# Row chunks of 2 MB in four slots instead of 1 MB in six, in a graph convolution on eight cores

## The chip, the cores and the metric

One Trainium2 chip; the same program runs on all 8 of its cores, each with its own slice of the work, without any exchange between cores. The metric is the device time of the slowest core in microseconds (us), the median of several runs. For the kernel before it is 835.62 us (834.63 to 835.73, three runs).

Each core has TensorE (PE; PEld is its weight load), VectorE (DVE), ScalarE (ACT), GpSimd (POOL) and SyncE (SP), which here issues every DMA. SBUF is the memory on the core; one tensor in it has 128 partitions.

## The reference, cut to what matters

```python
h = jnp.maximum(_layernorm(x, axis=-1), 0.0)            # x: 8192 x 256
adj_hat = adj + jnp.eye(adj.shape[0], dtype=adj.dtype)  # adj: 8192 x 8192, float32
d = 1.0 / jnp.sqrt(adj_hat.sum(axis=1))
norm_adj = d[:, None] * adj_hat * d[None, :]
return x + (norm_adj @ h) @ W.T + b                     # W: 256 x 256
```

The row sums of `adj_hat` need every row of `adj` in full. The product needs, on the core that makes output rows r, the rows r of `adj`, and `d` of all 8192 rows. No core tells another its sums, so each core reads all of `adj` once: 256 MB of float32.

## The kernel before, in words

The 8192 rows are cut into 64 tiles of 128. A core owns 8 tiles (1024 output rows), which come last in its own order; the other 56 are the loop `for tile in range(FT)` that every engine runs.

**Rows and columns.** The host hands over `adj_rows` (56 tiles of 128 whole rows, each row padded by 64 elements) for the row sums, and `adj_cols` (the core's own rows of `adj`, turned, in pairs of tiles) for the product. A tile of `adj_rows` is 4 MB. Line 29 gives the width of a chunk, 2048 columns: a tile comes in four chunks of 1 MB, and one chunk is 8 KB in each of 128 partitions. Only the last two chunks of the last tile are cut smaller (`LAST_PIECES`: 1024, 1024, and 1024, 640, 384 columns). Chunks go round through `CHUNK_SLOTS = 6` buffers. A pair of `adj_cols` (1 MB) goes into one of 8 buffers `t_tiles`, or for the core's own tiles into `t_own`.

**Order of the transfers.** SP issues all in one queue, in program order (lines 231 to 250). Before a chunk it waits until the chunk that had the slot is summed (line 238). Behind the fourth chunk of an even tile come that tile's pairs of `adj_cols`, none, one or two; every eighth tile one of `x`.

**Summing.** A chunk's number n decides who sums it: DVE takes even n with one TENSOR_REDUCE over the columns (line 413), ACT takes odd n with an ACTIVATE that writes the chunk back to its place and adds it up on the way (line 348). Each gives one column of `parts`. When both counts are reached, DVE adds the parts of the tile to `total` (line 458), POOL takes the power -0.5 (`root`, line 336), and DVE refines it and makes `scale` (lines 419, 421, 434). DVE starts the next tile's chunks only behind this.

**POOL** normalises `x` pair by pair (lines 287 to 298), and on odd tiles adds the pairs of `adj_cols` to `lane_sums` (lines 311, 312), which gives the sums of the core's own rows. These stand in its order ahead of the `root` of the same tile. On tiles 17, 19, 21 and 23 it also has one of the core's own pairs to normalise.

**PE.** For the first 52 tiles (`LATE = 52`) ACT scales the normalised features (`dh`, line 380, a ring of `DH_SLOTS = 4`) and PE multiplies them with the columns (line 475). The core's own 8 tiles follow two at a time behind tiles 46 to 49. For the last four tiles the order of the two products is exchanged: `g_late` (features times W) is made ahead, DVE scales it (`dg`, line 429), and PE adds its product, block by block of the 8 own tiles, straight into the output (line 534). Behind tile 54's come those of `weighted(1)` (line 521), and then those of tile 55, the last. DVE adds the residual block by block (line 465), and SP stores it in five DMAs.

Of the kernel before, what the change touches and what calls it, by code (L numbers as in the profile page):

```python
# [25 lines left out]
LN_EPS = 1e-5  # L26

CHUNK = 2048
LAST_PIECES = [(CHUNK // 2, CHUNK // 2), (CHUNK // 2, CHUNK * 5 // 16, CHUNK * 3 // 16)]  # L30
WIDTHS = [[CHUNK] * (N // CHUNK)] * (FT - 1) + [[CHUNK] * (N // CHUNK - 2) + [w for s in LAST_PIECES for w in s]]
CHUNKS = [(tile, sum(w[:i]), width) for tile, w in enumerate(WIDTHS) for i, width in enumerate(w)]
FIRST_CHUNK = [sum(map(len, WIDTHS[:tile])) for tile in range(FT + 1)]
CHUNK_SLOTS = 6
PIECES_AT = FIRST_CHUNK[FT] - sum(map(len, LAST_PIECES))
PIECE_PLACES = [(PIECES_AT + s, sum(widths[:i])) for s, widths in enumerate(LAST_PIECES) for i in range(len(widths))]
PARTS = max(map(len, WIDTHS)) + 1
# [2 lines left out]
GROUP = OT  # L40
GROUP_PAIRS = GROUP // 2
X_SLOTS = 2
DH_SLOTS = 4
NORM_AHEAD = 3

# [33 lines left out]
def gnn_kernel(nc, x_rows, adj_rows, adj_cols, w_t, bias, out_rows):  # L80
# [3 lines left out]
    with ExitStack() as ctx:  # L84
        def sb(name, shape):
            return ctx.enter_context(nc.sbuf_tensor(name, shape, f32))
# [16 lines left out]
        ident = sb("ident", [P, P])  # L103
        ones = sb("ones", [P, 1])
        minus_half = sb("minus_half", [P, OT])
        stats = sb("stats", [P, TILES, 6])
        meanvar = sb("meanvar", [P, TILES, 2])
        var_eps = sb("var_eps", [P, TILES])
        rstd = sb("rstd", [P, TILES])
        newton = sb("newton", [P, OT])  # L110
        parts = sb("parts", [P, FT, PARTS])
        total = sb("total", [P, FT])
        root = sb("root", [P, FT])
        newton_row = sb("newton_row", [P, FT])
# [2 lines left out]
        own_d = sb("own_d", [P, OT])  # L117
        own_scale = sb("own_scale", [P, OT])

        h_turned = sb("h_turned", [P, FT - LATE, F])  # L120
        g_late = sb("g_late", [P, FT - LATE, F])
        dg = sb("dg", [P, 2, F])

        m_t = x_ring[(FT // GROUP) % X_SLOTS][:, :, :].rearrange("p a f -> p (a f)").rearrange(
# [53 lines left out]
        def x_of(pair):  # L179

            group, i = divmod(pair, GROUP_PAIRS)
            return (x_own if pair >= PAIRS else x_ring[group % X_SLOTS]), 2 * i
# [9 lines left out]
        def chunk_of(n):  # L192

            at, first = PIECE_PLACES[n - PIECES_AT] if n >= PIECES_AT else (n, 0)
            return chunk[at % CHUNK_SLOTS][:, first:first + CHUNKS[n][2]]

        def landed(n):

            if n >= PIECES_AT:
                return piece_in[n - PIECES_AT], 16  # L200
            return chunk_in[n % CHUNK_SLOTS], 16 * (n // CHUNK_SLOTS + 1)

        block = ctx.enter_context(nc.Block())

        @block.sync
        def _(sp):
            def cols_of(pair):
                return adj_cols[pair][:, 0:2 * OWN].rearrange("p (a n) -> p a n", a=2)

            def load_x(group):  # L210
                if group * GROUP_PAIRS >= PAIRS:
                    sp.dma_start(x_own[:, :, :], x_rows[group]).then_inc(x_own_in, 16)
                    return
                if group >= X_SLOTS:

                    sp.wait_ge(dh_ready, GROUP * (group - X_SLOTS + 1))
                sp.dma_start(x_ring[group % X_SLOTS][:, :, :], x_rows[group]).then_inc(x_in[group % X_SLOTS], 16)

            def load_t(pair):
                if pair >= PAIRS:  # L220
                    k = pair - PAIRS
                    sp.dma_start(t_own[:, 2 * k:2 * k + 2, :], cols_of(pair)).then_inc(own_in[k], 16)
                    return
                before = pair - T_SLOTS
                if before >= 0:

                    sp.wait_ge(t_added, T_ORDER.index(before) + 1)
                    sp.wait_ge(tile_done, 2 * before + 2)
                sp.dma_start(t_tiles[pair % T_SLOTS][:, :, :], cols_of(pair)).then_inc(t_in[pair % T_SLOTS], 16)

            load_x(0)
            sp.dma_start(wt[:, :, :], w_t).then_inc(wt_in, 16)
            sp.dma_start(bias_row[0:1, :], bias).then_inc(bias_in, 16)
            for n, (tile, first, width) in enumerate(CHUNKS):
                if n >= CHUNK_SLOTS:

                    before = (PIECE_PLACES[n - PIECES_AT][0] if n >= PIECES_AT else n) - CHUNK_SLOTS
                    sp.wait_ge(act_summed if before % 2 else dve_summed, before // 2 + 1)
                sp.dma_start(chunk_of(n), adj_rows[tile, :, first:first + width]  # L239
                             ).then_inc(landed(n)[0], 16)  # L240

                if n != FIRST_CHUNK[tile] + 3:
                    continue
                if tile % 2 == 0:
                    for pair in T_LOADS[tile // 2]:
                        load_t(pair)
                if tile % GROUP == 1 and tile + GROUP < FT:
                    load_x(tile // GROUP + 1)
                if tile == GROUP + 3:
                    load_x(TILES // GROUP - 1)  # L250

            for first, behind in STORES:
                sp.wait_ge(result_ready, behind)
                sp.dma_start(out_rows[:, first:behind, :], x_own[:, first:behind, :]).then_inc(out_stored, 16)
            sp.wait_ge(out_stored, 16 * len(STORES))

        @block.gpsimd
        def _(pool):
# [20 lines left out]
            pool.memset(minus_half[:, :], -0.5)  # L279
            pool.memset(ones[:, :], 1.0)  # L280
            pool.memset(ones_row[0:1, :], 1.0)
            pool.memset(parts[:, 0:FT - 1, len(WIDTHS[0])], 1.0)
            pool.memset(parts[:, FT - 1, len(WIDTHS[-1]):len(WIDTHS[-1]) + 1], 1.0)
            pool.memset(lane_sums[:, :], 0.0).then_inc(consts_ready, 1)
            pool.wait_ge(consts_ready, 1)

# [53 lines left out]
        def _(act):  # L340
            def sum_chunks(tile, which):
                for i in which:
                    n = FIRST_CHUNK[tile] + i
                    if n % 2 == 0:
                        continue
                    act.wait_ge(*landed(n))
                    rows = chunk_of(n)
                    nc.scalar.activation(rows, rows, ACT.Copy,  # L348
                                         accum_out=parts[:, tile, i:i + 1]).then_inc(act_summed, 1)

            act.wait_ge(bias_spread, 1)
            nc.scalar.copy(bias_all[:, :], bias_ps).then_inc(bias_ready, 1)
            for tile in range(FT):
                chunks = list(range(len(WIDTHS[tile])))
                sum_chunks(tile, chunks[:2])
                if tile == OWN_SUMS_AT + 2:
                    act.wait_ge(own_scale_ready, 1)
                    act.wait_ge(h_ready, NORM_ORDER.index(TILES // 2 - 1) + 1)
# [9 lines left out]
                if tile == LATE:  # L368
# [2 lines left out]
                    for k in range(IH):  # L371
                        last = nc.scalar.copy(m_t[:, 0, BANK * k:BANK * k + BANK], m_ps[:, k, :])
                    last.then_inc(m_by_act, 1)
                sum_chunks(tile, chunks[2:])
                if tile < LATE:
                    act.wait_ge(scale_ready, tile + 1)
                    if tile >= DH_SLOTS:
# [13 lines left out]
        def _(dve):  # L391
            def statistics(pair):
                group, _ = divmod(pair, GROUP_PAIRS)
                x, i = x_of(pair)
                if pair >= PAIRS:
                    dve.wait_ge(x_own_in, 16)
                else:
                    dve.wait_ge(x_in[group % X_SLOTS], 16 * (group // X_SLOTS + 1))
                for k in range(2):
                    last = nc.vector.bn_stats(stats[:, 2 * pair + k, :], x[:, i + k, :])  # L400
                last.then_inc(stats_step, 1)
                dve.wait_ge(stats_step, NORM_ORDER.index(pair) + 1)
                for k in range(2):
                    last = nc.vector.bn_aggr(meanvar[:, 2 * pair + k, :], stats[:, 2 * pair + k, :])  # L404
                last.then_inc(stats_ready, 1)

            def sum_chunks(tile, which):
                for i in which:
                    n = FIRST_CHUNK[tile] + i
                    if n % 2:  # L410
                        continue
                    dve.wait_ge(*landed(n))
                    nc.vector.tensor_reduce(parts[:, tile, i:i + 1], chunk_of(n), AX, ALU.add).then_inc(dve_summed, 1)  # L413

            def scale_of(tile):

# [22 lines left out]
                statistics(pair)  # L439
            for tile in range(FT):  # L440
                chunks = list(range(len(WIDTHS[tile])))
                sum_chunks(tile, chunks[:2])
                for pair in NORMS.get(tile, []):
                    statistics(pair)
                if tile == LATE:

                    dve.wait_ge(tile_done, LATE)
                    for k in range(IH):
                        last = nc.vector.tensor_copy(m_t[:, 1, BANK * k:BANK * k + BANK], m_ps[:, IH + k, :])
                    last.then_inc(m_by_dve, 1)  # L450
                sum_chunks(tile, chunks[2:])
                if tile == OWN_SUMS_AT + 1:
                    dve.wait_ge(own_summed, 1)
                    nc.vector.tensor_copy(own_total[:, :], own_sums_ps).then_inc(own_total_ready, 1)

                dve.wait_ge(dve_summed, (FIRST_CHUNK[tile + 1] + 1) // 2)
                dve.wait_ge(act_summed, FIRST_CHUNK[tile + 1] // 2)
                nc.vector.tensor_reduce(total[:, tile:tile + 1], parts[:, tile, 0:len(chunks) + 1], AX,  # L458
                                        ALU.add).then_inc(total_ready, 1)
                scale_of(tile)  # L460

# [113 lines left out]
```

## Time and profile before

| what | us |
|---|---|
| median of three runs | 835.62 |
| the profiled execution | 843.42 |
| its span, first to last instruction, slowest core (core 7) | 841.3 |
| spans of the eight cores | 838.7 to 841.3 |
| PE busy in the span | 357.2 (42%) |
| DVE busy | 336.7 (40%) |
| POOL busy | 320.8 (38%) |
| ACT busy | 258.7 (31%) |
| DMA packets of the main queue, share of 16 engines' span | 98.2% |
| share of the chain that ended last: DMA of `chunk<-adj_rows` | 85% |

Busy time is what an engine spent in its own instructions. A DMA is carried out by 16 DMA engines, which each take a sixteenth of it; the DMA share of a stretch is their mean busy share, and GB/s is what they moved. The chain that ended last is followed from the last instruction back to what released it, and so on. No compute engine is busy for half of the span, while the DMA engines have next to no idle time.

### The profile page before, as it was taken

The numbers are of one execution on the slowest core, as the hardware profiler recorded it, in microseconds if no ns is written. First come the engines' busy times: TensorE is split into PE (matmuls) and PEld (weight loads), VectorE is DVE, ScalarE is ACT, GpSimd is POOL, SyncE is SP. The second block draws the span as 40 slices with busy tenths as digits, with TensorE's granted clock in tenths as the row PEclk, the third lists the DMA queues.
The fourth block names the chain that finished last, engine by engine and source line by source line (L and its number), as shares of the span: only waits on it lengthen the run. The fifth ranks groups of instructions, "written<-read, shape, count | busy, mean of one in ns | idle before, by whom it ended". The sixth has DMA issues, their size and how long they took to land.

```text
span 841.3 us, 2989 instructions; the slowest of 8 cores (838.7 to 841.3 us)
## 1 busy us (share of the span) xinstructions
PE 357.2 (42%) x618; PEld 155.8 (19%) x618; DVE 336.7 (40%) x477; ACT 258.7 (31%) x296; POOL 320.8 (38%) x403
## 2 busy tenths in 40 slices
PE   0253253333324322524334343435343345798646
PEld 0121021111111100101111111112111112333435
DVE  3334234234244333444334433334443344443545
ACT  1323223322332232233223333323332234433432
POOL 5544554542634375475642244134223422220000
PEclk9966756666766867757866786666667666799967
DMA  8999999999999999999999999999999999999994
GB/s 258 342 339 333 339 336 339 337 334 338 344 331 340 333 336 341 326 344 337 339 328 342 340 340 338 333 333 337 337 337 337 342 335 335 333 337 340 336 339 168
DMA packets 39332, 278.34 MB, mean 331 GB/s; under 512 B 4369, under 2 KB 4754, under 8 KB 5778
## 3 DMA queue, kind: packets, MB, share of 16 engines
q1 hardware_dynamic: 39314, 278.15, 98.2%
q14 instruction: 13, 0.11, 0.0%
q8 instruction: 5, 0.08, 0.0%
HBM read 277.09 MB, written 1.05 MB: 331 GB/s over the span
## 4 chain that ended last, share of the span: by engine, by line
DMA 85%; ACT 5%; issue 5%; POOL 2%; DVE 2%; PE 1%; SPq 0%; POOLq 0%; DVEq 0%
DMA chunk<-adj_rows 85%; ACT chunk L348 5%; DVE parts L413 1%; POOL lane_sums L312 1%; POOL lane_sums L311 1%; PE banks L534 1%; SPq L239 0%; POOL h_own L296 0%; POOL root L336 0%; DVE newton_row L419 0%; POOL rstd L270 0%; DVE stats L400 0%; POOLq L84 0%; DVE scale L434 0%; DVE newton_row L421 0%
## 5 line engine op out<-in xcount | busy, mean ns | idle before, releaser
L475 PE MATMUL banks<-t_tiles,dh 128*128 128x512 f32 x416 | 293.1, 870 | 453.3 <-ACT dh L380 453.3
L413 DVE TENSOR_REDUCE parts<-chunk 128x1 f32<-128x2048 f32 (+1 forms) x114 | 256.4, 2249 | 257.5 <-DMA chunk<-adj_rows 257.3
L348 ACT ACTIVATE chunk<-chunk 128x2048 f32<-128x2048 f32 (+1 forms) x113 | 213.7, 1891 | 440.2 <-DMA chunk<-adj_rows 440.2
L475 PEld LDWEIGHTS banks<-t_tiles,dh 128*128 128x128 f32 x416 | 114.4, 289 | 630.6 <-issue 620.6
L336 POOL TENSOR_TENSOR root<-total,minus_half 128x1 f32<-128x1 f32 x56 | 31.0, 554 | 327.3 <-DVE total L458 327.0
L458 DVE TENSOR_REDUCE total<-parts 128x1 f32<-128x5 f32 (+1 forms) x56 | 8.9, 158 | 157.6 <-ACT chunk L348 157.5
L311 POOL TENSOR_TENSOR lane_sums<-lane_sums,t_tiles 128x1024 f32<-128x1024 f32 x28 | 65.6, 2342 | 4.5 <-DMA t_tiles<-adj_cols 4.0
L312 POOL TENSOR_TENSOR lane_sums<-lane_sums,t_tiles 128x1024 f32<-128x1024 f32 x28 | 65.6, 2344 | 2.2
L296 POOL TENSOR_SCALAR x_ring<-x_ring,meanvar 128x256 f32<-128x256 f32 x56 | 63.7, 1146 | 2.9
L291 POOL TENSOR_SCALAR var_eps<-meanvar 128x2 f32<-128x2 f32 x32 | 7.3, 228 | 149.8 <-DVE meanvar L404 149.6
L380 ACT ACTIVATE dh<-x_ring,scale 128x256 f32<-128x256 f32 x52 | 26.4, 508 | 121.9 <-DVE scale L434 121.9
L419 DVE TENSOR_SCALAR newton_row<-root,total 128x1 f32<-128x1 f32 x56 | 15.3, 273 | 68.4 <-POOL root L336 68.4
L534 PE MATMUL banks<-dg,t_tiles 128*128 128x256 f32 x64 | 21.4, 508 | 16.5 <-DVE dg L429 16.5
L475 PE MATMUL banks<-t_own,h_own 128*128 128x512 f32 x64 | 28.1, 592 | 0.0
L400 DVE BATCH_NORM_STATS2 stats<-x_ring 128x6 f32<-128x256 f32 x56 | 20.8, 413 | 8.0 <-DMA x_ring<-x_rows 8.0
L270 POOL TENSOR_TENSOR rstd<-var_eps,minus_half 128x2 f32<-128x2 f32 x32 | 22.9, 715 | 2.7
L348 ACT ACTIVATION_READ_ACCUMULATOR chunk<-chunk 128x1 f32 x113 | 21.1, 186 | 0.0
L534 PEld LDWEIGHTS banks<-dg,t_tiles 128*128 128x128 f32 x64 | 16.4, 262 | 21.5 <-issue 18.2
L475 PEld LDWEIGHTS banks<-t_own,h_own 128*128 128x128 f32 x64 | 12.2, 190 | 15.3 <-issue 15.3
L434 DVE TENSOR_SCALAR scale<-root,newton_row,rstd 128x1 f32<-128x1 f32 x52 | 14.2, 273 | 1.9
L311 POOL TENSOR_TENSOR lane_sums<-lane_sums,t_own 128x1024 f32<-128x1024 f32 x4 | 9.4, 2352 | 0.3
L312 POOL TENSOR_TENSOR lane_sums<-lane_sums,t_own 128x1024 f32<-128x1024 f32 x4 | 9.4, 2349 | 0.3
(47 smaller groups left out, 110.8 us busy)
## 6 DMA issues: line engine op xcount, KB each, us to landing
chunk<-adj_rows SPq DMA_DIRECT2D x222, 1024.0 KB, 19.6
t_tiles<-adj_cols SPq DMA_DIRECT2D x28, 1024.0 KB, 20.0
x_ring<-x_rows SPq DMA_DIRECT2D x7, 1024.0 KB, 22.7
t_own<-adj_cols SPq DMA_DIRECT2D x4, 1024.0 KB, 22.1
chunk<-adj_rows SPq DMA_DIRECT2D x3, 512.0 KB, 15.5
x_own<-x_rows SPq DMA_DIRECT2D x1, 1024.0 KB, 25.5
out_rows<-x_own SPq DMA_DIRECT2D x3, 256.0 KB, 2.3
chunk<-adj_rows SPq DMA_DIRECT2D x1, 320.0 KB, 16.0
```

The source lines that it names most:

```text
L270: step(pool.tensor_tensor(out, v, minus_half[:, 0:n], ALU.pow))
L296: last = pool.tensor_scalar(h_of(tile), x[:, i + k, :], meanvar[:, tile, 0:1], 0.0, ALU.subtract, ALU.max)
L311: step(pool.tensor_tensor(lane_sums[:, :], lane_sums[:, :], t_of(2 * pair), ALU.add))
L312: pool.tensor_tensor(lane_sums[:, :], lane_sums[:, :], t_of(2 * pair + 1), ALU.add).then_inc(t_added, 1)
L336: pool.tensor_tensor(root[:, tile:tile + 1], total[:, tile:tile + 1], minus_half[:, 0:1], ALU.pow).then_inc(root_ready, 1)
L348: nc.scalar.activation(rows, rows, ACT.Copy, accum_out=parts[:, tile, i:i + 1]).then_inc(act_summed, 1)
L380: nc.scalar.activation(dh[:, tile % DH_SLOTS, :], h_of(tile), ACT.Copy, scale=scale[:, tile:tile + 1]).then_inc(dh_ready, 1)
L400: last = nc.vector.bn_stats(stats[:, 2 * pair + k, :], x[:, i + k, :])
L413: nc.vector.tensor_reduce(parts[:, tile, i:i + 1], chunk_of(n), AX, ALU.add).then_inc(dve_summed, 1)
L419: nc.vector.tensor_scalar(n, y, y, s, ALU.mult, ALU.mult).then_inc(newton_step, 1)
L475: last = nc.tensor.matmul(m_ps[:, IH * f + k, :], features[:, P * f:P * f + P], t_of(tile)[:, BANK * k:BANK * k + BANK], start=start, stop ...
L534: last = nc.tensor.matmul(out_ps[:, k, :], t_of(tile)[:, P * k:P * k + P], dg[:, tile % 2, :], start=False, stop=tile == FT - 1, skip_grou ...
```

## The change

A chunk becomes 4096 columns, 2 MB, 16 KB in each partition; a tile has two of them, and there are four slots. Even n are still DVE's and odd n ACT's, so that DVE sums the first half of each tile and ACT the second. The last half of the last tile is cut into 2048, 1024, 640 and 384 columns, which lie in one slot. The pairs of `adj_cols` are issued behind the second chunk of a tile, as before behind its last.

Six slots of 8 KB a partition were 48 KB, four of 16 KB are 64 KB. For the room, the statistics of `x` get two places that are used in turn, `dh` has three slots, and the three late buffers (`h_turned`, `g_late`, `dg`) lie in `t_own`, whose content was read for the last time behind tile 49; the first of them is written on tile 51.

```diff
-CHUNK = 2048
-LAST_PIECES = [(CHUNK // 2, CHUNK // 2), (CHUNK // 2, CHUNK * 5 // 16, CHUNK * 3 // 16)]
-WIDTHS = [[CHUNK] * (N // CHUNK)] * (FT - 1) + [[CHUNK] * (N // CHUNK - 2) + [w for s in LAST_PIECES for w in s]]
+CHUNK = 4096
+LAST_PIECES = [(CHUNK // 2, CHUNK // 4, CHUNK * 5 // 32, CHUNK * 3 // 32)]
+WIDTHS = [[CHUNK] * (N // CHUNK)] * (FT - 1) + [[CHUNK] * (N // CHUNK - 1) + [w for s in LAST_PIECES for w in s]]
-CHUNK_SLOTS = 6
+CHUNK_SLOTS = 4
-DH_SLOTS = 4
+DH_SLOTS = 3
...
-        stats = sb("stats", [P, TILES, 6])
+        stats = sb("stats", [P, 2, 2, 6])
...
-        h_turned = sb("h_turned", [P, FT - LATE, F])
-        g_late = sb("g_late", [P, FT - LATE, F])
-        dg = sb("dg", [P, 2, F])
+        spare = t_own[:, :, :].rearrange("p a n -> p (a n)")
+        h_turned = spare[:, 0:1024].rearrange("p (a f) -> p a f", a=FT - LATE)
+        g_late = spare[:, 1024:2048].rearrange("p (a f) -> p a f", a=FT - LATE)
+        dg = spare[:, 2048:2048 + 2 * F].rearrange("p (a f) -> p a f", a=2)
...
-                if n != FIRST_CHUNK[tile] + 3:
+                if n != FIRST_CHUNK[tile] + 1:
                     continue
...
-                sum_chunks(tile, chunks[:2])
+                sum_chunks(tile, chunks[:1])
...
-                sum_chunks(tile, chunks[2:])
+                sum_chunks(tile, chunks[1:])
```

The last two pairs of lines stand in ACT's loop and in DVE's alike: what each does in the middle of a tile now stands between the first chunk and the rest.

**SP, some tiles in the middle.** The DMAs of four tiles and of what is loaded between them, before and then after; `chunk<-adj_rows` is a row chunk, `t_tiles<-adj_cols` a pair of columns, `x_ring<-x_rows` eight tiles of `x`.

```order
L239 DMA chunk<-adj_rows 128x2048 x8
L229 DMA t_tiles<-adj_cols 128x2048 x2
L239 DMA chunk<-adj_rows 128x2048 x4
L217 DMA x_ring<-x_rows 128x2048
L239 DMA chunk<-adj_rows 128x2048 x4
```

```order
L245 DMA chunk<-adj_rows 128x4096 x4
L235 DMA t_tiles<-adj_cols 128x2048 x2
L245 DMA chunk<-adj_rows 128x4096 x2
L223 DMA x_ring<-x_rows 128x2048
L245 DMA chunk<-adj_rows 128x4096 x2
```

The order of the bytes is the same; half as many row DMAs, each of twice the width, carry them.

**DVE, an odd tile on which one of the core's own pairs has its statistics.** From the tile's first chunk to its `scale`, before and then after; `parts<-chunk` sums a chunk, `stats<-x_own` and `meanvar<-stats` are what POOL's normalising waits for, `total<-parts` adds up the tile.

```order
L413 TENSOR_REDUCE parts<-chunk 128x1
L400 BN_STATS stats<-x_own 128x6 x2
L404 BN_AGGR meanvar<-stats 128x2 x2
L413 TENSOR_REDUCE parts<-chunk 128x1
L458 TENSOR_REDUCE total<-parts 128x1
L419 TENSOR_SCALAR newton_row<-root,total 128x1
L421 TENSOR_SCALAR newton_row<-newton_row 128x1
L434 TENSOR_SCALAR scale<-root,newton_row,rstd 128x1
```

```order
L421 TENSOR_REDUCE parts<-chunk 128x1
L408 BN_STATS stats<-x_own 128x6 x2
L412 BN_AGGR meanvar<-stats 128x2 x2
L467 TENSOR_REDUCE total<-parts 128x1
L428 TENSOR_SCALAR newton_row<-root,total 128x1
L430 TENSOR_SCALAR newton_row<-newton_row 128x1
L443 TENSOR_SCALAR scale<-root,newton_row,rstd 128x1
```

The statistics now stand behind a sum of 4096 columns instead of 2048, and DVE's second sum of the tile is gone.

**ACT, the end.** From the copies for the exchange of the two products (`x_ring<-banks`, tile 52) to its last sum, before and then after.

```order
L348 ACTIVATE chunk,parts<-chunk 128x2048
L372 COPY x_ring<-banks 128x512 x2
L348 ACTIVATE chunk,parts<-chunk 128x2048 x6
L348 ACTIVATE chunk,parts<-chunk 128x1024
L348 ACTIVATE chunk,parts<-chunk 128x640
```

```order
L379 COPY x_ring<-banks 128x512 x2
L355 ACTIVATE chunk,parts<-chunk 128x4096 x3
L355 ACTIVATE chunk,parts<-chunk 128x2048
L355 ACTIVATE chunk,parts<-chunk 128x640
```

ACT's last sum of tiles 52, 53 and 54 is one of 4096 columns instead of one of 2048; of the last tile it has 2048 and 640 columns instead of 2048, 1024 and 640.

## Rows read from the trace of the kernel before

**Rows 1.** The page: the span in 40 equal slices, packets, and the main DMA queue

```profile
DMA  8999999999999999999999999999999999999994
GB/s 258 342 339 333 339 336 339 337 334 338 344 331 340 333 336 341 326 344 337 339 328 342 340 340 338 333 333 337 337 337 337 342 335 335 333 337 340 336 339 168
DMA packets 39332, 278.34 MB, mean 331 GB/s; under 512 B 4369, under 2 KB 4754, under 8 KB 5778
q1 hardware_dynamic: 39314, 278.15, 98.2%
```

**Rows 2.** The page's DMA issues: count, KB each, median us from issue to landing

```profile
chunk<-adj_rows SPq DMA_DIRECT2D x222, 1024.0 KB, 19.6
```

**Rows 3.** Waits of SP's queue: us in total, times, longest

```profile
SPq L239 <- DVE parts L413: 462.6, 109, 9.9
SPq L239 <- ACT chunk L348: 244.5, 104, 3.4
```

**Rows 4.** Windows, core 7: us, busy by engine, PEclk, DMA share, GB/s

```profile
42.00:420.00 378.00, 136.81 (x192) 53.31 (x192) 142.71 (x204) 106.92 (x119) 187.30 (x204) 0.68 1.00 337
420.00:800.00 380.00, 189.58 (x344) 81.57 (x345) 160.65 (x218) 129.60 (x153) 108.14 (x148) 0.73 1.00 337
...
820.00:824.00 4.00, 1.10 (x3) 0.95 (x4) 2.25 (x5) 0.92 (x2) 0.55 (x1) 0.50 0.99 290
824.00:826.00 2.00, 2.00 (x6) 1.57 (x5) 0.95 (x1) 0.57 (x1) 0.00 (x0) 0.50 0.94 328
826.00:828.00 2.00, 2.00 (x8) 1.68 (x7) 0.29 (x1) 1.43 (x2) 0.00 (x0) 0.74 0.63 240
828.00:830.00 2.00, 2.00 (x9) 1.69 (x8) 0.93 (x1) 1.03 (x2) 0.00 (x0) 0.81 0.30 113
830.00:832.00 2.00, 2.00 (x10) 1.68 (x9) 1.72 (x2) 0.95 (x4) 0.00 (x0) 0.81 0.06 21
```

**Rows 5.** The same window on the cores with the most and the least GB/s

```profile
820.00:824.00 4.00, 1.46 (x4) 1.22 (x5) 2.60 (x5) 0.57 (x2) 0.55 (x1) 0.50 0.98 319
...
820.00:824.00 4.00, 1.86 (x5) 1.53 (x6) 3.00 (x5) 0.16 (x2) 0.55 (x1) 0.50 0.94 282
```

**Rows 6.** Groups by line and shape: busy us, mean ns of one

```profile
L413 DVE TENSOR_REDUCE parts<-chunk 128x1 f32<-128x2048 f32 x111 | 253.4, 2283 | 253.4 <-DMA chunk<-adj_rows 253.2
L348 ACT ACTIVATE chunk<-chunk 128x2048 f32<-128x2048 f32 x111 | 211.9, 1909 | 437.8 <-DMA chunk<-adj_rows 437.8
...
L413 DVE TENSOR_REDUCE parts<-chunk 128x1 f32<-128x1024 f32 x2 | 2.4, 1219 | 4.0 <-DMA chunk<-adj_rows 4.0
L348 ACT ACTIVATE chunk<-chunk 128x1024 f32<-128x1024 f32 x1 | 1.1, 1057 | 1.5 <-DMA chunk<-adj_rows 1.5
```

**Rows 7.** Timeline of DVE's longest hold: start us, us, [idle before <-releaser]

```profile
324.74 0.74 DVE L400 BATCH_NORM_STATS2 stats<-x_own 128x6 f32<-128x256 f32 x2
...
340.01 0.56 POOL L336 TENSOR_TENSOR root<-total,minus_half 128x1 f32<-128x1 f32 x1
340.61 0.27 DVE L419 TENSOR_SCALAR newton_row<-root,total 128x1 f32<-128x1 f32 x1 [6.56 <-POOL root L336]
...
341.11 0.27 DVE L434 TENSOR_SCALAR scale<-root,newton_row,rstd 128x1 f32<-128x1 f32 x1
```

**Rows 8.** Timeline of the last 25 us: ACT, DVE and PE

```profile
818.92 1.91 ACT L348 ACTIVATE chunk<-chunk 128x2048 f32<-128x2048 f32 x1 [4.29 <-DMA chunk<-adj_rows]
...
822.90 5.82 PE L534 MATMUL banks<-dg,t_tiles 128*128 128x256 f32 x16 [5.79 <-DVE dg L429]
...
828.55 4.38 PE L521 MATMUL banks<-wt,x_ring 128*128 128x256 f32 x16
...
833.41 0.41 DVE L429 TENSOR_SCALAR dg<-g_late,root,newton_row 128x256 f32<-128x256 f32 x1
...
833.97 4.46 PE L534 MATMUL banks<-dg,t_tiles 128*128 128x256 f32 x16 [1.04 <-DVE dg L429]
```

More of the change, by code:

```diff
@@ L110, in gnn_kernel @@
         newton = sb("newton", [P, OT])
-        parts = sb("parts", [P, FT, PARTS])
+        parts = sb("parts", [P, (FT - 1) * (len(WIDTHS[0]) + 1) + PARTS])
         total = sb("total", [P, FT])
@@ L195, in chunk_of, with part_of @@
             return chunk[at % CHUNK_SLOTS][:, first:first + CHUNKS[n][2]]
+        def part_of(tile, i, count=1):
+            at = (len(WIDTHS[0]) + 1) * tile + i
+            return parts[:, at:at + count]
         def landed(n):
@@ L281, in _ @@
             pool.memset(ones_row[0:1, :], 1.0)
-            pool.memset(parts[:, 0:FT - 1, len(WIDTHS[0])], 1.0)
-            pool.memset(parts[:, FT - 1, len(WIDTHS[-1]):len(WIDTHS[-1]) + 1], 1.0)
+            whole = len(WIDTHS[0]) + 1
+            pool.memset(parts[:, 0:whole * (FT - 1)].rearrange("p (t i) -> p t i", i=whole)[:, :, whole - 1], 1.0)
+            pool.memset(part_of(FT - 1, len(WIDTHS[-1])), 1.0)
             pool.memset(lane_sums[:, :], 0.0).then_inc(consts_ready, 1)
@@ L348, in sum_chunks @@
                     nc.scalar.activation(rows, rows, ACT.Copy,
-                                         accum_out=parts[:, tile, i:i + 1]).then_inc(act_summed, 1)
+                                         accum_out=part_of(tile, i)).then_inc(act_summed, 1)
             act.wait_ge(bias_spread, 1)
@@ L393, in statistics @@
                 group, _ = divmod(pair, GROUP_PAIRS)
+                step = NORM_ORDER.index(pair)
                 x, i = x_of(pair)
@@ L399, in statistics @@
                 for k in range(2):
-                    last = nc.vector.bn_stats(stats[:, 2 * pair + k, :], x[:, i + k, :])
+                    last = nc.vector.bn_stats(stats[:, step % 2, k, :], x[:, i + k, :])
                 last.then_inc(stats_step, 1)
-                dve.wait_ge(stats_step, NORM_ORDER.index(pair) + 1)
+                dve.wait_ge(stats_step, step + 1)
                 for k in range(2):
-                    last = nc.vector.bn_aggr(meanvar[:, 2 * pair + k, :], stats[:, 2 * pair + k, :])
+                    last = nc.vector.bn_aggr(meanvar[:, 2 * pair + k, :], stats[:, step % 2, k, :])
                 last.then_inc(stats_ready, 1)
@@ L412, in sum_chunks @@
                     dve.wait_ge(*landed(n))
-                    nc.vector.tensor_reduce(parts[:, tile, i:i + 1], chunk_of(n), AX, ALU.add).then_inc(dve_summed, 1)
+                    nc.vector.tensor_reduce(part_of(tile, i), chunk_of(n), AX,
+                                            ALU.add).then_inc(dve_summed, 1)
             def scale_of(tile):
@@ L441, in _ @@
                 chunks = list(range(len(WIDTHS[tile])))
-                sum_chunks(tile, chunks[:2])
+                sum_chunks(tile, chunks[:1])
                 for pair in NORMS.get(tile, []):
@@ L450, in _ @@
                     last.then_inc(m_by_dve, 1)
-                sum_chunks(tile, chunks[2:])
+                sum_chunks(tile, chunks[1:])
                 if tile == OWN_SUMS_AT + 1:
@@ L457, in _ @@
                 dve.wait_ge(act_summed, FIRST_CHUNK[tile + 1] // 2)
-                nc.vector.tensor_reduce(total[:, tile:tile + 1], parts[:, tile, 0:len(chunks) + 1], AX,
+                nc.vector.tensor_reduce(total[:, tile:tile + 1], part_of(tile, 0, len(chunks) + 1), AX,
                                         ALU.add).then_inc(total_ready, 1)
```

## The prediction

> **What bounds the kernel now.** I began with the slices of the page [rows 1]: from the second slice to the last but one the 16 DMA engines are busy in nine tenths or more, moving 326 to 344 GB/s. Exact windows say 1.00 of the engines and 337 GB/s in both halves of the loop [rows 4], whether PE, DVE and POOL have much or little to do beside it. The DMA queue is never empty: a chunk is issued 19.6 us before it lands [rows 2], six times the 3.11 us (1.049 MB at 337 GB/s) that its own bytes take, and SP's long waits [rows 3] are only for a free slot, behind full queues. So the span is the bytes at the rate, between a few us of start and a tail.
>
> Two readings of the same 337 GB/s are possible, and the change separates them. Either the memory gives no more, or each DMA engine loses something at every packet and would go faster with larger ones. A packet is one partition's run of a DMA: of 39332 packets 5778 are under 8 KB [rows 1], the remaining 33554 are, but for a few, the 128 packets of each of the 262 DMAs of 1 MB. The tail tells something: at 820 to 824 us the engines have come to the pieces of 1024 columns, packets of 4 KB, and are still 0.98, 0.94 and 0.99 busy, but move 319, 282 and 290 GB/s [rows 4, 5]. These are the highest and the lowest of the eight cores and core 7; the three average 297, with 0.97 of the engines.
>
> **The change, part by part.**
>
> *Packets of 16 KB.* 111 row DMAs of 2 MB carry 232.8 MB, 690.8 us at 337 GB/s. The trace has no packet of this size in the main queue, so I bound it. At 337 GB/s an engine takes 8192 x 16 / 337 = 389 ns for 8 KB. At 820 to 824 us it takes, if all packets there were of 4 KB, 4096 x 16 x 0.97 / 297 = 214 ns. The difference, 175 ns, is for 4 KB of bytes, and 39 ns is left for the packet. A 16 KB packet then takes 2 x 389 - 39 = 739 ns, 355 GB/s: 232.8 MB in 655.8 us, 35 us less. This is the far end: it supposes that the memory gives 355, where no 21 us slice shows more than 344 [rows 1]. The near end is nothing: the fall at 820 us could be the mixture of small packets at an end, where engines run out one after another. Below nothing I see no packet cost. I take 342 GB/s, which the second slice shows from this memory with packets of 8 KB [rows 1], a third of the way to the far end: 690.8 - 680.7 = 10.1 us less. Mixing is why I do not go further: 15% of the bytes, columns and `x`, keep 8 KB.
>
> A rule speaks against a gain of this size. The Trainium skill's page "DMA: Bandwidth & Descriptors", section "Why small descriptors are slow (HBM only)", puts the loss at about 3 cycles a packet beside one per 32 bytes, so 4 KB packets would be 1% slower than 8 KB ones; the rows here fall by 12%. By the rule the change would give an estimated 0.6%, 4 us, and the sum below would be 832.3 us.
>
> *Summing.* DVE takes 2283 ns for 2048 columns and 1219 for 1024 [rows 6], 1.04 ns a column, so 4096 take 4.41 us. ACT takes 1909 and 1057, so 3.61 us, and its reading of the accumulator on top as before. Both have some 12.4 us a tile of 4 MB. Off the path: 0.
>
> *Holding a slot longer.* DVE sums the first half of tile t+1 only behind the scale of tile t. The longest hold is on an odd tile whose normalising and additions stand ahead of `root` on POOL: from DVE's statistics at 324.74 to the end of its scale at 341.38 are 16.6 us, 6.56 of them waiting for POOL [rows 7]. After the change a sum of 4.41 stands ahead of that, so that DVE is free 21.0 us after the first half landed. The next tile's first half lands two chunks of 6.22 us later: it waits 8.6 and is summed in 4.4, 13.0 us in its slot. Behind it three chunks are queued, 18.7 us, and one or two pairs of columns, 3.1 or 6.2. The DMA engines are out of step: their share goes from 0.94 to 0.06 between 825 and 831 us [rows 4], so the first is some 6 us ahead of the last, and it still has 2.7 to 5.9 us of work. Cost 0. Without that cover each us counts once on each of three or four tiles.
>
> *SP.* The queue stands for a free slot as before. The wait of `x` for `dh` of an older tile and that of the column pairs for `tile_done` come nearer, since issuing now runs two tiles ahead instead of one and a half. Either holds up what is queued behind it by a few us, with three chunks in flight: 0.
>
> *The tail.* After the last landing nothing changes: 384 columns on DVE and 640 on ACT as before. But tile 54's last sum on ACT, the one at 818.92 [rows 8], has 4096 columns, 3.61 instead of 1.91 us. Its `dg` and its 16 matmuls (822.90) start 1.7 us later, and so do the 16 behind (828.55 for 4.38 us), to which the last 16 come in PE's order. PE waited 1.04 us for the last `dg` there [rows 8], so 0.7 us remain on the path. Between 0 and 1.7.
>
> *The rest.* Two places for the statistics, written and read by DVE in turn, the three-slot `dh` ring (PE is done with a tile long before) and the buffers in `t_own`: no wait that ends last. 0.
>
> Sum: -10.1 + 0.7 = -9.4 us. Made against the profiled execution (843.42 us, span 841.3), which is 7.8 us or 0.9% over the median; scaled by that, the difference stays -9.4 within 0.1. 835.6 - 9.4 = 826.2 us.
>
> **The rivals.**
>
> *A, the packet is the limit.* The rate goes to 348 to 355 GB/s: 22 to 35 us less, 801 to 814 us, about 808. For it: the fall by 12% with full engines. Against it: the slices at 344 at most. The Trainium skill, "HBM Reference", section "Access", gives a core of a pair that streams together about 358 GB/s, and no run here shows that; at that rate 40 us would go, an estimate.
>
> *B, the memory is the limit, or packets stay at 8 KB.* The rate stays at 337, the tail costs 0.7: 836.3 us. For it: the same 337 in both halves, with different loads beside it [rows 4]. If 16 KB runs were carried as two packets, the page would still count some 37,500 packets.
>
> *C, slower: the engines drift apart.* With B's rate, half as many packets with delays twice as large drift 1.4 times as far, where delays fall at random. Now the four windows from 824 to 832 us lose 2 x (0.06 + 0.37 + 0.70 + 0.94) = 4.1 us in unused engines [rows 4]. Times 1.4 that is 1.7 us more, at the end of the row chunks, plus the 0.7: 838.0 us. It decides if the rate gains less than 2.4 us, below about 338.2 GB/s. For it: the 6 us between engines. Against it: nothing says that delays go by packets rather than bytes.
>
> *D, slower: the queue runs dry* on the tiles with the long hold. With a hold 3 us over that of above, each of three tiles loses a little; 6 us longer gives some 3 us a tile, 845 us. Against it: the margin.
>
> **How the numbers follow.** Forecast 0.43, with its own range 339 to 348 GB/s, so 815 to 832 us; A 0.15; B 0.21; C 0.16; D 0.05. About 0.2%, 1.7 us, is what a measurement can tell from no change. Faster: forecast and A, 0.58. Same: B, 0.21. Slower: C and D, 0.21. The range for 8 in 10 goes from inside A, 806, to just past C, 839.
>
> **What would show it.** Right: some 23,000 packets on the page instead of 39,332 (14,208 of 16 KB, the rest as now less the completions), slices at 340 to 346, the engines still at 1.00, and PE no longer idle ahead of its last 16 matmuls. Wrong: slices at 337 as now (B, and C if the last landings spread by more than 6 us); slices at 350 (A); a DMA share under 0.97 around 320 us (D). A tail longer by more than 2 us behind the last landing would mean that I mis-sized PE's order.

## The result, and the profile after

The changed kernel takes 828.85 us (828.04 to 830.81, 5 runs) beside 835.53 us for the kernel before (834.63 to 835.73, 5 runs): ratio 0.9925, 95% interval 0.991 to 0.9939, 6.7 us faster. The forecast was 826.2 us. Later series gave 0.9992 and 0.9987 for the same two kernels, so the size of this gain is a question of its own, which the experiments below take up.

The profiled execution took 830.81 us, with spans of 823.0 to 828.6 us; core 2 was the slowest. The page's slices, packets and main queue, which answer to [rows 1]:

```profile
DMA  9999999999999999999999999999999999999994
GB/s 281 344 341 340 346 342 328 348 333 340 342 343 347 339 339 350 334 346 339 341 340 344 341 348 341 341 348 344 342 338 344 345 345 341 342 343 346 343 342 153
DMA packets 23201, 278.31 MB, mean 336 GB/s; under 512 B 2577, under 2 KB 2962, under 8 KB 3730
q1 hardware_dynamic: 23186, 278.15, 98.3%
```

The bytes are the same and the packets are 23,201 instead of 39,332, so the 16 KB runs are carried as one packet each. The DMA engines are as busy as before, and the slices are higher. The windows of core 2 say it more exactly; they answer to [rows 4] (us, busy by engine, granted clock of PE, DMA share, GB/s):

```profile
42.00:420.00 378.00, 135.89 (x186) 53.27 (x187) 137.75 (x182) 99.02 (x71) 185.84 (x204) 0.66 1.00 341
420.00:790.00 370.00, 192.01 (x354) 82.30 (x353) 159.96 (x192) 122.17 (x99) 109.45 (x149) 0.74 1.00 343
...
810.00:812.00 2.00, 0.00 (x0) 0.00 (x0) 1.04 (x5) 0.12 (x2) 0.55 (x1) 0.55 0.97 323
812.00:814.00 2.00, 1.90 (x5) 1.57 (x6) 2.00 (x1) 0.00 (x0) 0.00 (x0) 0.50 0.74 259
814.00:816.00 2.00, 2.00 (x6) 1.63 (x5) 2.00 (x1) 1.31 (x1) 0.00 (x0) 0.50 0.31 121
816.00:818.00 2.00, 2.00 (x8) 1.64 (x7) 1.97 (x4) 1.52 (x4) 0.00 (x0) 0.74 0.03 11
```

341 and 343 GB/s in the two halves of the loop, where the kernel before had 337 and 337. The unused share of the engines at the end, 2 x (0.03 + 0.26 + 0.69 + 0.97) = 3.9 us, is what it was (4.1 us).

The longest hold of DVE, in the chain of waits of the changed kernel (start us, us, what); it answers to [rows 7]:

```profile
321.44 4.42 DVE parts L421
325.86 0.67 DVE stats L408 x2
...
341.06 0.57 POOL root L343
341.65 0.28 DVE newton_row L428
...
342.42 4.33 DVE parts L421
```

From the first half's sum to the next first half's are 21.0 us, with POOL's normalising and additions between, and yet the DMA engines stay full around it:

```profile
300.00:320.00 20.00, 5.18 (x8) 2.08 (x8) 6.79 (x12) 4.72 (x4) 11.63 (x13) 0.67 0.99 338
320.00:340.00 20.00, 6.39 (x8) 2.49 (x8) 5.48 (x6) 3.71 (x2) 12.35 (x12) 0.59 1.00 333
```

SP's own waits (us in total, times, longest) show two kinds that [rows 3] did not have:

```profile
SPq L223 <- ACT dh L387: 19.2, 5, 11.4
SPq L234 <- PE banks L484: 3.5, 3, 1.6
```

These are the loads of `x` behind an older `dh`, and of the column pairs behind an older product. They hold up SP, not the DMA engines, which were full while SP stood for 11.4 us:

```profile
390.00:402.00 12.00, 2.06 (x5) 0.70 (x3) 1.92 (x10) 0.16 (x1) 9.21 (x11) 0.78 1.00 343
```

The last 25 us, which answer to [rows 8] (start us, us, engine, line, [idle before <-releaser]):

```profile
806.41 3.62 ACT L355 ACTIVATE chunk<-chunk 128x4096 f32<-128x4096 f32 x1 [8.82 <-DMA chunk<-adj_rows]
...
812.11 6.13 PE L543 MATMUL banks<-t_own,t_tiles 128*128 128x256 f32 x16 [6.96 <-DVE t_own L438]
...
817.91 0.16 DVE L467 TENSOR_REDUCE total<-parts 128x1 f32<-128x6 f32 x1
818.07 3.62 PE L530 MATMUL banks<-wt,x_ring 128*128 128x256 f32 x16
...
819.23 0.41 DVE L438 TENSOR_SCALAR t_own<-t_own,root,newton_row 128x256 f32<-128x256 f32 x1
821.52 3.62 PE L543 MATMUL banks<-t_own,t_tiles 128*128 128x256 f32 x16
```

ACT's last sum of tile 54 takes 3.62 us instead of 1.91. PE is then still at `weighted(1)` when the last `dg` is ready at 819.6, and the last 16 matmuls start 1.9 us later. Before, PE was waiting for `dg` on the slowest core [rows 8].

### The profile page after: what moved, and what is told of

It is laid out like the page before. It is cut to its first block, busy times and chain, and to the rows that moved or that the text cites. A ratio compares the mean times of both kernels' runs of the same rounds, so it can differ in the third digit from the quotient of the medians.

```text
span 828.6 us, 2710 instructions; the slowest of 8 cores (823.0 to 828.6 us)
## 1 busy us (share of the span) xinstructions
PE 354.7 (43%) x618; PEld 154.2 (19%) x618; DVE 330.2 (40%) x421; ACT 241.0 (29%) x184; POOL 320.7 (39%) x403
## 2 busy tenths in 40 slices
DMA packets 23201, 278.31 MB, mean 336 GB/s; under 512 B 2577, under 2 KB 2962, under 8 KB 3730
## 4 chain that ended last, share of the span: by engine, by line
DMA 72%; DVE 10%; POOL 7%; issue 6%; PE 2%; ACT 1%; SPq 0%; POOLq 0%; DVEq 0%
DMA chunk<-adj_rows 72%; DVE parts L421 8%; POOL lane_sums L319 1%; POOL lane_sums L318 1%; ACT chunk L355 1%; POOL x_ring L303 1%; POOL h_own L303 1%; PE banks L543 1%; PE banks L484 1%; POOL x_own L335 1%; POOL root L343 1%; POOL rstd L276 1%; DVE stats L408 0%; PE banks L530 0%; DVE x_own L474 0%
## 5 line engine op out<-in xcount | busy, mean ns | idle before, releaser
L355 ACT ACTIVATE chunk<-chunk 128x4096 f32<-128x4096 f32 (+2 forms) x57 | 201.5, 3535 | 402.3 <-DMA chunk<-adj_rows 402.2
L421 DVE TENSOR_REDUCE parts<-chunk 128x1 f32<-128x4096 f32 (+2 forms) x58 | 249.0, 4296 | 128.9 <-DMA chunk<-adj_rows 128.9
L467 DVE TENSOR_REDUCE total<-parts 128x1 f32<-128x3 f32 (+1 forms) x56 | 8.6, 154 | 245.4 <-ACT chunk L355 245.1
L543 PE MATMUL banks<-t_own,t_tiles 128*128 128x256 f32 x64 | 19.0, 463 | 16.7 <-DVE t_own L438 16.7
L543 PEld LDWEIGHTS banks<-t_own,t_tiles 128*128 128x128 f32 x64 | 15.0, 239 | 20.6 <-issue 17.8
L355 ACT ACTIVATION_READ_ACCUMULATOR chunk<-chunk 128x1 f32 x57 | 10.6, 186 | 0.0
```

The source lines that it names most:

```text
L355: nc.scalar.activation(rows, rows, ACT.Copy, accum_out=part_of(tile, i)).then_inc(act_summed, 1)
L421: nc.vector.tensor_reduce(part_of(tile, i), chunk_of(n), AX, ALU.add).then_inc(dve_summed, 1)
L543: last = nc.tensor.matmul(out_ps[:, k, :], t_of(tile)[:, P * k:P * k + P], dg[:, tile % 2, :], start=False, stop=tile == FT - 1, skip_grou ...
```

## The experiments

They ran in three series, each beside the kernel before: 1 to 4, then 5 to 8 on the same chip, and 9 on another chip. Which chip the first comparison had is not on record. The kernel before took 836.32 us in the first of these series, 844.16 and 844.23 us in the other two, and 835.53 in the first comparison. Times are therefore compared only within a series, as ratios to the kernel before, and between kernels of the same series. The diffs below leave out the semaphores; the small pieces of the last half tile keep one DMA each.

**1. Packets of 8 KB again, everything else as changed.**

```diff
-sp.dma_start(chunk_of(n), adj_rows[tile, :, first:first + width])
+for k in range(2):
+    sp.dma_start(chunk_of(n)[:, part * k:part * k + part],
+                 adj_rows[tile, :, first + part * k:first + part * k + part])
```

> The changed kernel, but each 2 MB row chunk is fetched by two DMAs of 2048 columns each (8 KB a partition), into the same four slots, summed in the same way. Theory (packet size): the rate goes back to 337 GB/s, so the 6.7 us are lost again and about 0.7 us of the later sums stay, 836 us. Rival (depth: 8 MB of slots in flight instead of 6): nothing is lost, 829 us. Rival (number of DMAs and of their completions, 2577 small packets instead of 4369): back to 836 as well, to be told apart by the split into partitions.

Measured: 836.76 us, 1.0004 (0.9993 to 1.0016). The windows of its slowest core:

```profile
42.00:420.00 378.00, 135.34 (x184) 52.69 (x184) 135.78 (x183) 96.90 (x70) 183.78 (x204) 0.66 1.00 340
420.00:790.00 370.00, 189.43 (x344) 80.20 (x344) 158.84 (x188) 124.53 (x100) 110.86 (x149) 0.74 1.00 340
```

The time is that of the kernel before, so 8 MB of slots instead of 6 give nothing that can be told. The rate is not: 340 GB/s with 8 KB packets, in an execution of 836.6 us. The 337 GB/s of [rows 4] belong to an execution of 843.42 us, 7.8 us over the median of the timed runs. The step from 337 to 342 between the two profiles is thus for more than half (3 of 5 GB/s) a difference of level between executions, not of packets.

**2. Two DMAs of 64 partitions.**

```diff
+for k in range(2):
+    sp.dma_start(chunk_of(n)[P // 2 * k:P // 2 * k + P // 2, :],
+                 adj_rows[tile, P // 2 * k:P // 2 * k + P // 2, first:first + width])
```

> The changed kernel, but each row chunk is fetched by two DMAs of 64 partitions by 4096 columns, so that there are as many DMAs of 1 MB as before the change while a packet keeps 16 KB. Theory (packet size): 829 us, as the changed kernel, slices at 340 to 346 GB/s. Rival (number of DMAs): 836 us. Rival (depth): 829 us.

Measured: 1303.66 us, far from all three theories, so it tells none of them apart. The DMA engines were full and moved a third less:

```profile
42.00:420.00 378.00, 89.17 (x120) 34.44 (x120) 88.99 (x108) 63.25 (x45) 106.62 (x112) 0.60 1.01 226
420.00:1200.00 780.00, 243.40 (x384) 99.55 (x384) 202.72 (x256) 151.84 (x115) 188.18 (x239) 0.62 1.00 217
```

**3. Packets of 4 KB.** As experiment 1 with four DMAs of 1024 columns.

> The changed kernel, but each row chunk is fetched by four DMAs of 1024 columns, 4 KB a partition. Theory in the size that the prediction gave it (39 ns a packet, read at the tail): 4 KB packets run at about 297 GB/s, the 232.8 MB take 784 us instead of 681, about 930 us. Theory in a smaller size, one fixed cost a packet fitted to the step from 8 to 16 KB (7.4 us for 64 packets a MB fewer): twice that step on top of the 8 KB kernel, 836 + 15 = 851 us. Rival (depth): 829 us, at most a few us more for SP's issuing.

Measured: 859.87 us, 1.0283 (1.0268 to 1.0298), 23.1 us over the 8 KB of experiment 1 in the same series.

```profile
42.00:420.00 378.00, 132.45 (x181) 51.84 (x182) 134.28 (x177) 97.43 (x71) 173.95 (x193) 0.66 0.99 330
420.00:790.00 370.00, 179.68 (x291) 72.53 (x290) 148.78 (x184) 112.71 (x86) 119.90 (x158) 0.70 1.00 330
```

330 GB/s, not 297. 222 MB in binary units are 28,416 packets more at 4 KB than at 8 KB, 1776 for each of 16 engines: 23.1 us / 1776 = 13 ns a packet, a third of the 39 ns that the prediction read at the tail. Both sizes of the theory (930 and 851 us) missed, and depth as the only cause (829) is out.

The 23.1 us are the price of the whole split. Four DMAs a chunk also mean 222 more completions for each engine, and SP needed longer to issue one (ns, shortest, median and longest; then from issue to landing in us):

```profile
L251 SPq DMA_DIRECT2D chunk<-adj_rows x444: 327/1057/6177, 2.0 to 824.3; - x148
DMA to landing us min/median/max: 5.8/17.7/26.1
```

In experiment 1 the median issue took 443 ns. But the DMA engines were at 0.99 and 1.00, and no chunk landed less than 5.8 us behind its issue, so they did not run out of work. The packets themselves took 196.8 ns at 4 KB and 383.8 at 8 KB in experiment 1, as the traces' mean over 42 to 790 us on the eight cores: 9.8 ns more for two halves than for one whole. Most of the 13 ns lies there.

**4. `weighted(1)` a tile earlier.**

```diff
-                if tile == FT - 2:
+                if tile == FT - 3:
                     weighted(1)
```

> The changed kernel with the 16 matmuls of weighted(1) behind tile 53's product instead of tile 54's. In the profile of the changed kernel PE is busy with them until 821.5 us while the last dg is ready at 819.6, so that the last 16 matmuls start 1.9 us late. Theory (the late sum of tile 54 puts PE's order on the path): 1 to 2 us less than the changed kernel, about 827.3 us, and an idle PE ahead of its last 16 matmuls. Rival (the end is set by the last landing alone): 829 us.

Measured: 833.05 us, 0.9963 (0.9951 to 0.9975). The end of it on its slowest core, core 4 (timeline, then windows, with PE's granted clock before the DMA share):

```profile
821.59 0.41 DVE L438 TENSOR_SCALAR t_own<-t_own,root,newton_row 128x256 f32<-128x256 f32 x1
822.15 5.77 PE L543 MATMUL banks<-t_own,t_tiles 128*128 128x256 f32 x16 [2.19 <-DVE t_own L438]
```

```profile
820.00:822.00 2.00, 0.00 (x0) 0.00 (x0) 1.23 (x5) 0.00 (x0) 0.55 (x1) 0.81 0.00 0
822.00:828.00 6.00, 5.77 (x16) 4.33 (x16) 3.43 (x9) 0.00 (x0) 0.00 (x0) 0.63 0.23 87
823.00:826.00 3.00, 3.00 (x8) 2.34 (x8) 1.87 (x4) 0.00 (x0) 0.00 (x0) 0.50 0.23 87
```

PE now waits for `dg`, as expected, and the last matmuls start with it. But on core 4 they take 5.77 us instead of 3.62: the granted clock was 0.81 while PE idled for 2.19 us, and 0.50, which is 1.2 GHz, for three us of the matmuls. In the changed kernel PE was busy right up to them and the clock stood at 1.00, 2.4 GHz. So there 1.9 us are gained and 2.15 lost. Idling alone does not do it, as core 6 of the same execution shows:

```profile
821.63 3.69 PE L543 MATMUL banks<-t_own,t_tiles 128*128 128x256 f32 x16 [3.03 <-DVE t_own L438]
```

```profile
820.00:822.00 2.00, 0.37 (x2) 0.38 (x3) 0.84 (x3) 0.00 (x0) 0.54 (x1) 1.00 0.00 0
822.00:826.00 4.00, 3.32 (x16) 2.58 (x14) 3.43 (x8) 0.00 (x0) 0.00 (x0) 1.00 0.39 143
```

Three cores (2, 6 and 7) took 3.69 us after 3.0 us of idling, and need 8.6 to 9.3 us from `total` to the end. The other five took 5.38 to 6.58 us after 2.19 to 4.76 us of idling, and need 10.6 to 11.6. The theory fell on its price, on the cores whose clock fell; what decides which cores these are is not shown. With 16 KB packets it stands 3.7 us under experiment 1 in the same series.

**5. The changed kernel once more.**

> The changed kernel itself once more, beside the others of this call on the same chip, since the gain is under 1%. If the first comparison holds: ratio 0.991 to 0.994, about 829.5 us beside 836. If the kernel with weighted(1) moved (0.9963) showed what 16 KB packets are worth by themselves, then 0.996, about 833 us.

Measured: 842.49 us, 0.9992 (0.9977 to 1.0008), in the series in which the kernel before takes 844.16. Neither expectation holds, and the interval takes in 1. Its windows:

```profile
42.00:420.00 378.00, 133.46 (x184) 51.69 (x184) 134.82 (x179) 96.66 (x69) 180.50 (x202) 0.67 1.00 335
420.00:790.00 370.00, 187.67 (x321) 77.94 (x322) 155.06 (x188) 118.93 (x94) 114.15 (x151) 0.71 1.00 338
```

335 and 338 GB/s with the same 16 KB packets that ran at 341 and 343.

**6. One DMA of 2 MB with packets of 8 KB.** The host leaves a gap of 64 elements in the middle of each 4096 columns; a row's pitch in memory becomes 8384 elements instead of 8256.

```diff
+two = adj_rows[tile, :, at:at + 2 * (width // 2 + GAP)].rearrange(
+    "p (a n) -> p a n", a=2)[:, :, 0:width // 2]
+sp.dma_start(chunk_of(n).rearrange("p (a n) -> p a n", a=2), two)
```

> The changed kernel, but the host leaves a gap of 64 elements in the middle of each 4096 columns, so that one DMA of 2 MB has two runs of 8 KB a partition: as many DMAs and completions as the changed kernel, packets of 8 KB as before the change. Theory (packet size): 836 us, as with two DMAs by columns. Rival (number of DMAs and completions): 829 us, as the changed kernel. The page should count some 37,400 packets, of which 2577 are completions.

Measured: 846.39 us, 1.0025 (1.0014 to 1.0036), with 37,409 packets on the page. That is 3.9 us over experiment 5 beside it, with as many DMAs and completions. The number of DMAs is not what gives the gain; that the longer pitch costs something is not excluded. The windows of the two profiled executions hardly differ:

```profile
42.00:420.00 378.00, 133.14 (x184) 51.98 (x184) 134.83 (x179) 96.54 (x69) 179.63 (x201) 0.66 1.00 336
420.00:790.00 370.00, 185.81 (x324) 77.41 (x325) 155.63 (x188) 119.97 (x96) 114.68 (x151) 0.72 1.00 338
```

**7. Two DMAs, even and odd partitions.**

```diff
+for k in range(2):
+    sp.dma_start(chunk[n % CHUNK_SLOTS][k:P:2, :], adj_rows[tile, k:P:2, first:first + width])
```

> The changed kernel, but each row chunk is fetched by two DMAs of 1 MB, one for the even and one for the odd partitions; packets stay at 16 KB. The split into the lower and the upper 64 partitions took 1304 us. Theory (there all 16 DMA engines wrote to one half of SBUF at a time, and that half took no more): with every second partition both halves are written at all times, and the time is that of the changed kernel, 829 us by packet size, or 836 us if the number of DMAs counts. Rival (64 partitions are slow in themselves): well over 1000 us again.

**8. `weighted(1)` in halves,** one behind tile 53 and one behind tile 54.

```diff
-            def weighted(f):
+            def weighted(f, blocks=range(OT)):
...
+                if tile == FT - 3:
+                    weighted(1, range(0, OT // 2))
                 if tile == FT - 2:
-                    weighted(1)
+                    weighted(1, range(OT // 2, OT))
```

> The changed kernel with weighted(1) cut in two: half of its matmuls behind tile 53's product and half behind tile 54's. With all of it behind tile 53 PE was idle for 2.2 us ahead of the last 16 matmuls, and they took 5.77 us instead of 3.62. Theory (PE must not be idle there, but must be done when dg is ready): the last 16 matmuls start with dg and run at the higher clock, 1.5 to 2 us less than the changed kernel, about 827.5 us. Rival (half the work behind tile 54 leaves PE at the lower clock): as with all of it moved, the same as the changed kernel or slower.

Measured: 842.60 us, 0.9985 (0.9972 to 0.9997), not apart from experiment 5. Its end, and `total` in the kernel before:

```profile
829.87 1.89 PE L530 MATMUL banks<-wt,x_ring 128*128 128x256 f32 x8
...
831.30 0.16 DVE L467 TENSOR_REDUCE total<-parts 128x1 f32<-128x6 f32 x1
...
832.62 0.41 DVE L438 TENSOR_SCALAR t_own<-t_own,root,newton_row 128x256 f32<-128x256 f32 x1
833.17 3.69 PE L543 MATMUL banks<-t_own,t_tiles 128*128 128x256 f32 x16 [1.41 <-DVE t_own L438]
```

```profile
832.09 0.16 DVE L458 TENSOR_REDUCE total<-parts 128x1 f32<-128x8 f32 x1
```

The mechanism works: PE starts the last 16 with `dg`, and after 1.41 us of idling they still take 3.69 us. They do so on all eight cores, after 0.33 to 1.76 us of idling. From `total` to the end of the span are 840.5 - 831.3 = 9.2 us, as in the kernel before (841.3 - 832.1), against 10.7 in the changed kernel (828.6 - 817.9). A difference of 1 us in 842 could not be told in this series.

**9. The changed kernel a third time, with the 8 KB kernel, the halves, and the kernel before at other addresses in one series.** The last has one more input ahead of the others (`spacer`, 17 MB, of which 256 bytes are loaded).

> The changed kernel, in one call with the two-by-columns kernel, which differs from it in the packets alone. The kernel before took 835.5 and 836.3 us in two series and 844.2 in a third, on the same chip in the last two, and the changed kernel 828.9 and 842.5. Theory (the memory of the whole chip gives about 1% less in some series, and then the packets decide less): 0.992 to 0.994 of the kernel before if that takes about 836 us, 0.998 to 1.000 if it takes about 844. Rival (the 0.9925 of the first comparison was chance): 0.996 to 1.000 whatever the kernel before takes.

> The kernel with weighted(1) in halves, in one call with the changed kernel. In its profile the time from the last landing to the end was 10.1 us as a mean of the cores, as before the change, where the changed kernel has 10.9 and 11.2. Theory (the order on PE is worth 0.8 to 1.1 us and nothing else differs): 0.1% under the changed kernel. Rival (no difference): within 0.05%.

> The changed kernel with two DMAs of 2048 columns for each chunk, so packets of 8 KB, in one call with the changed kernel. Theory (packet size): slower than the changed kernel by 0.3% (as one DMA with a gap was, 846.4 against 842.5 us, 0.46%) to 0.8%, and within 0.3% of the kernel before. Rival (packets do not matter, the rest of the change does): equal to the changed kernel within 0.15%.

> The kernel before with one more input of 17 MB ahead of the others, of which one row of 256 bytes is loaded at the start, so that the inputs lie at other addresses. Theory (where the inputs lie in memory decides the 1% between series): it differs from the kernel before by 0.3% or more. Rival (it is the state of the chip in a series, for all kernels alike): within 0.2% of the kernel before.

| kernel | us | ratio | interval |
|---|---|---|---|
| before | 844.23 | | |
| changed | 843.04 | 0.9987 | 0.9976 to 0.9997 |
| changed, `weighted(1)` in halves | 841.58 | 0.9976 | 0.9963 to 0.9988 |
| changed, packets of 8 KB | 844.74 | 1.0004 | 0.9994 to 1.0013 |
| before, other addresses | 845.15 | 1.0011 | 1.0003 to 1.002 |

The loops of the changed kernel and of its 8 KB twin:

```profile
42.00:420.00 378.00, 133.48 (x184) 51.80 (x184) 134.98 (x180) 96.69 (x71) 180.41 (x202) 0.66 1.00 337
420.00:790.00 370.00, 184.91 (x323) 77.25 (x324) 156.64 (x188) 119.86 (x96) 114.49 (x151) 0.74 1.00 338
```

```profile
42.00:420.00 378.00, 135.10 (x184) 52.56 (x184) 135.10 (x180) 96.76 (x71) 181.10 (x202) 0.66 1.00 337
420.00:790.00 370.00, 182.56 (x323) 76.15 (x324) 155.46 (x188) 119.83 (x96) 113.67 (x151) 0.73 1.00 338
```

The changed kernel's 0.9987 meets the theory for a series at 844 and the rival alike; only a series at 836 could have parted them. It is 1.7 us, 0.20%, under its 8 KB twin: between the theory's 0.3% and the rival's 0.15%, so both miss. Moving the inputs by 17 MB leaves the kernel before at its level, 0.1% off, as the rival had it. So this one move of the addresses, which no view shows, does not make the difference of 1% between series. The halves are 1.5 us under the changed kernel, the size that their theory gave, but not clear of noise: when the runs of each kernel are redrawn at random, 95 of 100 differences lie between -0.6 and 2.6 us.

**What the series say together.** 16 KB instead of 8 KB: 3.7 us (experiment 4 against 1, the tail of 4 being no shorter), 3.9 us (5 against 6, with another pitch), 1.7 us (in the last series, all else alike). The same redrawing gives 2.7 to 4.5, 1.3 to 5.2 and 0.5 to 2.6 us: none reaches zero. The change as a whole: 6.7, 1.7 and 1.2 us, the 1.7 not clear of noise. In the profiled executions the means of the eight cores from 42 to 790 us are 342.3 GB/s against 340.1 for the first of these pairs, 337.4 against 337.0 for the second and 337.8 against 337.0 for the third. Where the kernel before takes 844 us, both packet sizes run at 335 to 339 GB/s; where it takes 836, packets of 8 KB run at 340 and those of 16 KB at 341 to 343. That fits a memory that in the later series gives no more, whatever asks for it, and leaves the packets less to gain; it is argued from these rates, not shown. What lowers that level in a series, for all kernels alike and once on the same chip, stays open. So does why the first comparison gave 6.7 us, when 3.7 from the packets less the longer tail would make some 3.

## Why the prediction was right or wrong

**The bound** was read rightly. Only what changed the rate or the end changed the time; the DMA share of the loop stayed at 0.99 to 1.01 in every kernel.

**The rate.** Forecast was 342 GB/s, and the profile has 341 and 343; the count of packets was to be some 23,000 and is 23,201. But the term of -10.1 us was mis-sized, for two reasons. It started from 337 GB/s, the rate of an execution of 843.42 us, and was put on a median of 835.62, where 8 KB packets already run at 340: the prediction scaled the difference by 0.9% and kept it, where it should have asked which rate the timed runs had. From 340 to 342 GB/s the row bytes save 684.7 - 680.7 = 4.0 us, and the sum would have been a gain of 3.3 us. And the 39 ns a packet read at 820 to 824 us were mostly the end itself: 4 KB packets in the middle of the loop cost 13 ns more a packet, with all that the split brings, and the step to 16 KB saves 1.7 to 3.9 us / 888 packets per engine = 2 to 4 ns. The direction was read rightly; in its size the forecast was lucky. It came near the measured time because a third of a term that was too large was taken, and because the first comparison gave more than any later series.

The rule that was weighed against it, the Trainium skill's "DMA: Bandwidth & Descriptors", section "Why small descriptors are slow (HBM only)", had given an estimated 4 us for the 16 KB packets. The pairs agree with it better than with the 10.1 us: 1.7 to 3.9. From 8 to 4 KB the same rule makes an estimated 8 us, and there 23.1 were measured.

**The summing and the hold** came as worked out: 4.42 and 3.62 us for 4096 columns (4.41 and 3.61), 21.0 us from one first half's sum to the next (21.0). The DMA engines did not run dry, with 0.99 and 1.00 around the longest hold.

**SP** was to be held up by a few us; it was 11.4 us once for `x`. This cost nothing: the DMA share stayed at 1.00 in that stretch.

**The tail** was to cost 0.7 us. From the last landing of rows to the end the DMA packets of the traces give, as a mean of the eight cores, 10.1 us before and 10.9, 11.2 and 10.8 in three profiles of the changed kernel: 0.6 to 1.1 us. On the slowest core it was 1.5. The mechanism, PE's order, was the one named, and the halves of `weighted(1)` took it back to 10.1 and 10.0. Its size is loose: five other profiles with PE's order as changed (experiments 1, 3, 6 and 7 and the 8 KB twin) have 10.3 to 11.4.

**The rivals.** B (the memory is the limit) was given 0.21; the two later series, with 1.7 and 1.2 us gained, lie nearer to it than to the forecast. C is out: the unused engine share at the end did not grow (3.9 against 4.1 us), with packets twice as long. D is out with the hold, above. A is out: no 21 us slice passed 350 GB/s, and in experiment 5 none passed 343. The 358 GB/s that the prediction set beside A stand in the Trainium skill's "HBM Reference" under "Specifications (TRN2)", not under "Access".

## What to carry to other kernels

Ask first which rate the timed runs had: a profiled execution 0.9% over the median can be at another level of the rate, and a rate read from it is then not the rate that a change starts from. Larger packets were worth little here once they had 8 KB (0.2 to 0.5% for 16 KB) and more below (2.8% for 4 KB, split into twice as many DMAs). When a sum that feeds the last product gets longer, look at what stands between that product and the last in the engine's order, and try to split it rather than move it whole: moved whole, five of eight cores did the last product at a lower clock, and split, none of sixteen in two profiles.

## What the runs showed of the hardware that was not expected

- Two DMAs of 64 consecutive partitions by 16 KB in place of one of 128: 226 and 217 GB/s on the slowest core with all engines busy, 1303.66 us (six runs of 1257 to 1331). The same with every second partition: 337 GB/s and more, 841.15 us.
- The same kernel on the same chip takes 836.3 us in one series and 844.2 in the next, and 844.2 on another chip, each time with a spread under 5 us over 23 to 35 runs. The changed kernel with packets of 8 KB goes from 836.8 to 844.7 us. The rate of the loop goes with it, from 340 to 337 and 338 GB/s at 8 KB.
- 16 matmuls took 3.62 us right behind other matmuls at a granted clock of 1.00, and 3.69 after 1.41 or 3.03 us of idling, where it stayed at 1.00. They took 4.46 us after 1.04 us of idling in the kernel before [rows 8], at 0.81, and 5.77 after 2.19 us, where the clock was 0.81 ahead of them and 0.50 for three us of them.
